# Four middle steps of each stage as a two-iteration hardware loop, in a two-layer transformer kernel

### What does this kernel compute?

```python
shift1, scale1, gate1, shift2, scale2, gate2 = split(silu(c) @ ada_w + ada_b, 6)
h = norm(x) * (1 + scale1) + shift1          # layer 0: layernorm; layer 1: rmsnorm
q, k, v = heads(h @ qkv_w + qkv_b)
# layer 0: per token, head against head (16 x 16); layer 1: q, k normed, per head token against token
x = x + gate1 * (softmax(q @ k.T / sqrt(18)) @ v @ proj_w + proj_b)
h = norm(x) * (1 + scale2) + shift2
x = x + gate2 * (gelu(h @ fc1_w + fc1_b) @ fc2_w + fc2_b)   # width 1152
```

### Which lines change?

In each attention stage the steps 1 to 4 become a loop of two iterations over the pair number `k`, with two steps in its body; in each MLP stage the steps 2 to 5 do. `eng.Fori` is a loop in each engine's own program, with `k` in a register. Every batch number inside the body is then an expression in `k`: so are the values of the semaphore waits, the addresses in `x_sb` and `mod`, and the address of the gates in DRAM. A small helper, `held`, puts one wait value of the stacking DMAs into a register, as it is used more than once.

```diff
+def held(eng, value):
+
+    return value if isinstance(value, int) else eng.to_reg(value)
 def attention_steps(eng, step, first):
 
-    for i in range(first, 8):
+    for i in range(first, 1):
+        step(0, i)
+    with eng.Fori(0, 2) as k:
+        for i in (1, 2):
+            step(k, i)
+    for i in (5, 6, 7):
         step(0, i)
...
     step(0, -2)
     tail()
-    for i in range(-1, 7):
+    for i in (-1, 0, 1):
         step(0, i)
+    with eng.Fori(0, 2) as k:
+        for i in (2, 3):
+            step(k, i)
+    step(0, 6)
     ahead()
     step(0, 7)
...
-                made = B.n * 3 + (side + 1)
+                made = held(sp, B.n * 3 + (side + 1))
...
-                made = B.n * 3 + 3
+                made = held(sp, B.n * 3 + 3)
```

### Where does the old version spend its time?

How to read it: one execution, slowest core, us unless ns; L and a number is a source line. 1 busy time by engine, 2 the same in 40 slices (tenths; PEclk the granted TensorE clock), 3 DMA queues, 4 the chain that set the end, 5 groups by cost and what they waited for, 6 DMA issues and landing times. The chain is left out here.

```text
span 1072.9 us, 15287 instructions
## 1 busy us (share of the span) xinstructions
PE 860.4 (80%) x5592; PEld 758.6 (71%) x5592; DVE 505.7 (47%) x1103; ACT 376.3 (35%) x837; POOL 396.8 (37%) x479
## 2 busy tenths in 40 slices
PE   1687989988989894799993467778877786689997
PEld 0347888987989783799993456567666564589997
DVE  4443333334232224555567356666665553345552
ACT  2122323323233135223332235556545544323321
POOL 7122223213122112555654344335532411265653
PEclk9796676675666676899997678889888987799999
DMA  7535224133141341000200330232123204000002
GB/s 228 190 68 95 51 45 91 39 61 73 23 95 38 58 108 53 1 11 8 75 15 1 66 70 25 52 74 62 35 50 73 65 10 132 6 8 6 12 6 95
DMA packets 67739, 60.99 MB, mean 57 GB/s; under 512 B 37864, under 2 KB 52712, under 8 KB 67408
## 3 DMA queue, kind: packets, MB, share of 16 engines
q1 hardware_dynamic: 67664, 60.01, 23.6%
HBM read 26.14 MB, written 4.76 MB: 29 GB/s over the span
## 5 line engine op out<-in xcount | busy, mean ns | idle before, releaser
L1164 PE MATMUL ps<-wqkv,hs 128*128 128x288 f32 (+1 forms) x672 | 134.1, 367 | 9.9 <-DVE hs L899 3.3
L1409 PE MATMUL ps<-hs,big 128*128 128x256 f32 (+1 forms) x1008 | 129.8, 288 | 7.8 <-POOL hs L504 6.4
L1164 PEld LDWEIGHTS ps<-wqkv,hs 128*128 128x128 f32 (+1 forms) x672 | 124.2, 251 | 15.5 <-ACT y L644 5.8
L1409 PEld LDWEIGHTS ps<-hs,big 128*128 128x128 f32 (+1 forms) x1008 | 126.3, 196 | 9.0 <-issue 7.9
L530 POOL TENSOR_TENSOR o_lo<-o_y,o_hi 128x256 fp32r<-128x256 f32 x64 | 48.0, 750 | 224.5 <-DVE o_hi L983 224.5
L962 DVE TENSOR_REDUCE mx<-ps 128x2 f32<-128x512 f32 x128 | 85.7, 687 | 88.0 <-PE ps L1210 87.7
L709 ACT ACTIVATE prob<-ps 128x512 f32<-128x512 f32 x128 | 76.2, 597 | 131.3 <-PE ps L1266 130.9
L1422 PE MATMUL ps<-big,g_hi 128*128 128x288 f32 x576 | 118.6, 301 | 1.8 <-issue 1.8
L777 ACT ACTIVATE g_y<-ps 128x256 f32<-128x256 f32 x144 | 54.8, 384 | 163.2 <-PE ps L1409 156.2
L971 DVE TENSOR_REDUCE mx_tok<-ps 128x4 f32<-128x512 f32 x64 | 44.3, 692 | 127.9 <-PE ps L1223 118.1
L566 POOL TENSOR_TENSOR g_lo<-g_y,g_hi 128x768 fp32r<-128x768 f32 x48 | 88.9, 1854 | 38.6 <-DVE g_hi L1042 38.6
(11 more groups left out here) (109 smaller groups left out, 1501.6 us busy)
## 6 DMA issues: line engine op xcount, KB each, us to landing
big<-qk_hi SPq DMA_DIRECT2D x64, 252.0 KB
big<-qk_lo SPq DMA_DIRECT2D x32, 252.0 KB
ada_w<-in_ada_w SPq DMA_DIRECT2D x2, 2976.0 KB, 10.2
gate<-gates_scratch SPq DMA_DIRECT2D x32, 144.0 KB, 3.3
stage<-in_w SPq DMA_DIRECT2D x6, 576.0 KB, 6.9
stage<-in_wqkv SPq DMA_DIRECT2D x6, 432.0 KB, 6.8
stage<-in_w SPq DMA_DIRECT2D x6, 432.0 KB, 4.3
x_sb<-in_x SPq DMA_DIRECT2D x4, 576.0 KB, 8.3
```

Of the source, the lines that this page charges most:

```text
L1164: ins = pe.matmul(ps[:, bank, 0:D], hs[0:rows, B.par, a, tok], w[0:rows, b, cols], start=(n == 0), stop=(n == len(passes) - 1))
L1409: ins = pe.matmul(ps[:, BANK_F1[m % 3], 0:TOK], w1[0:rows, b, cols], hs[0:rows, B.par, a, :], start=(n == 0), stop=(n == len(passes) - 1))
```

### What were the times without the change?

| | before |
|---|---|
| time, median of 3 runs | 1073.96 us (1067.52 to 1074.71) |
| time of the profiled execution | 1074.71 us |
| its span in the profile | 1072.9 us |
| TensorE (PE) busy | 860.4 us (80%), 5592 matmuls |
| PE weight loads (PEld) busy | 758.6 us (71%) |
| VectorE (DVE) busy | 505.7 us (47%) |
| ScalarE (ACT) busy | 376.3 us (35%) |
| GpSimd (POOL) busy | 396.8 us (37%) |
| mean granted TensorE clock | 0.819 of full speed |
| instructions in the profile | 15287 |
| instruction queues q8 and q14 | 45 and 30 packets, 0.74 and 0.25 MB |

### What was predicted before the run?

The prediction took sequencer slack as the bound, with compute instructions unchanged: 4 us in layer 0's attention, 15 in layer 1's, 3 for MLPs, table loads and branches, 22 us in sum, giving 1096 us, range 1064 to 1145 us.

### Did it help?

The edit cost 0.7% of the run time.

The changed kernel took 1079.48 us (median of 10 runs, 1074.5 to 1086.28), the kernel before 1073.53 us beside it (10 runs, 1066.56 to 1077.15). The ratio is 1.007, with a 95% interval of 1.004 to 1.010: slower by about 6 us, and clear of no difference. The time lies in the range of 1064 to 1145 us, but the forecast was 1096 us, 22 us slower, and the likeliest case named was slower by over 1%.

What follows compares the result with a forecast made beforehand.

Steps and rivals of the forecast that it cites:

- the likeliest case named: Whole kernel: slower by over 1%, chance 0.64, against 0.22 for within 1% and 0.14 for faster by over 1%.
- the price of a register wait: Layer 1's attention: each register-valued wait adds 0.23 us to a TensorE-ScalarE round, from a 4.1 us issue pause over 18.
- 64 rounds between TensorE and ScalarE: Layer 1's attention: four rolled steps of 16 heads, each round lengthened by a register-valued wait, 15 us in all.
- Layer 0's attention: 4 us expected: Layer 0's looped attention steps: only hand-overs around the row of maxima grow, 1 us a step, 4 us in all.
- the slack read behind TensorE's matmuls: Layer 0's attention: TensorE busy 76.77 of 80 us, matmul groups about a microsecond, so next register values are worked out behind them.
- MLPs, table loads and branches: 3 us expected: MLPs' long matmul runs, ScalarE's added table loads in attention and the loops' branches back: 3 us together.
- That chain: Waits through the stacking DMAs, 27.6 us in 200: may stretch a little, counted in the range only.
- The strongest way to the other side: Shorter program removes two long TensorE code-wait pauses and hides register work: 1056 us; faster by over 1% had chance 0.14.

### Why was the prediction wrong in size?

The direction was right, and so was the stage: layer 1's attention, where the heads go back and forth between the engines, lost most. The kernel became 0.6 to 0.7% slower (1079.48 against 1073.53 us; ratio 1.007, interval 1.004 to 1.010), where 22 us or 2% were forecast.

The main cause of the loss that the traces place: batch numbers in registers make VectorE's program in layer 1's attention a little later (a pause of 0.13 instead of 0.03 us ahead of one cast), and from there on two of its instructions in each step run into products of GpSimd, above all the last part of the split of h (the normalized input, split into its rounded parts), which then takes 1.04 us instead of 0.56 us beside GpSimd's `o_lo` (the low part of the attention output). The four looped steps of that stage took 144.18 us before and 148.33 us after. With VectorE's program alone written out with constants, and loops on all other engines, they took 145.11 us; with a loop on VectorE alone 147.82 us; with register values but no loop at all 149.49 us. With all loops, and one wait that keeps GpSimd's `o_lo` behind the split, they took 145.52 us. So of the 4.15 us, 2.8 went when the two engines were kept apart, 2.2 of them in the splits themselves. Of the 1.3 us that were left, 0.9 us stand in the cast just ahead of the split, 0.52 instead of 0.29 us in each of the four steps, which that wait did not help. (Each stretch is read from one execution; the four kernels with the meeting lie between 147.8 and 149.5 us, the four without between 144.2 and 145.5 us. TensorE's lower clock lasted 3.4 us longer in the changed kernel's four steps than before, by estimate worth at most 1.7 us; it did not sort the eight kernels.) The two MLPs add 0.85 and 1.00 us.

The whole times do not confirm this by themselves. Against the kernel before, the kernel with register values and no loop came out 0.06% slower (interval -0.17 to 0.29%) and the one with a loop on VectorE alone 0.10% (-0.17 to 0.37%), though both have the long stretch; with the engines kept apart it was 0.09% (-0.29 to 0.47%), too wide to show the gain. The first of these intervals lies below the change's own, 0.4 to 1.0%. So the cause is shown for the stretches, and how much of it arrives at the end of the program is not.

**The step that failed: the price of a register wait.** The prediction took 64 rounds between TensorE and ScalarE at 0.23 us each, 15 us, from the pause at issue before the probability product. That pause was the wrong row: it is 4.1 us over 18 in the trace after as well, in a window that is in good part looped steps. What a register instruction takes stands in the trace after, among the records of the helper's line that makes the waits (a view of one line: minimum, median and maximum in ns):

```profile
L88 PEldq ALU_OP  x208: 32/32/42, 139.2 to 1043.9; - x104
...
L88 ACTq ALU_OP  x64: 35/35/43, 147.2 to 1045.4; - x64
L88 DVEq ALU_OP  x48: 40/40/57, 138.6 to 1045.3; - x48
L88 DVEq FUSED_REGOPS  x34: 46/53/64, 138.8 to 1038.5; - x34
```

These are the register instructions of the waits, 32 to 53 ns each; on TensorE, ScalarE and VectorE some nine in ten of all register instructions started while the engine was still busy with an instruction before. The 4.15 us are 0.065 us for each of the 64 rounds, less than a third of the price; and 2.9 us of them do not fall on the rounds, but on one place in each step, VectorE's way from the division to the next reduction (8.60 us over the four steps before, 11.53 us after).

**The hand-over that was not in the sum.** The prediction had no term for a meeting of VectorE and GpSimd. The trace before had shown that `o_lo` starts 0.06 us after the split of h ends (695.04 us, against 694.42 and 0.56 us). It looked for waits that get longer, not for an instruction that gets longer because its neighbour moved. The split took 0.56 us before and 1.04 us beside `o_lo`, in each of the four looped steps. Counted from the start of the division, the split came 0.42 us later in the step of batch 2: 0.18 us by a longer division and a pause, the rest mostly by the cast to `o_hi`, which had itself become 0.23 us longer beside GpSimd's product on `qk_row`; and `o_lo` came 0.17 us earlier, as GpSimd's products had become shorter. In the three other steps the split came 0.12 to 0.26 us later, and `o_lo` 0.34 to 0.47 us earlier: GpSimd moved more than VectorE. With registers on VectorE this cast was longer in all five kernels, in each looped step (once only 0.34 us), and in those steps of no other kernel. The Trainium skill, in "SBUF — State Buffer", section "Who interferes with whom", says that a VectorE instruction with two inputs in SBUF contends with a GpSimd instruction that reads SBUF, and that the order of issue decides which of the two is held up. The split has two inputs in SBUF and `o_lo` reads it; the lengthening by 0.48 us agrees. Which was issued first this trace does not settle: the two starts are 0.03 us apart, and the one recorded first is the one that became longer. For the cast ahead of it the recorded starts agree with that order: before, it started 0.03 us ahead of two GpSimd products, kept its 0.29 us, and they took 1.28 us; after, they started 0.06 us ahead of it and took 0.88 us, and the cast took 0.52 us. The order turned round where VectorE's pause ahead of the cast had grown by 0.1 us (from 0.03 to 0.13 us).

**Layer 0's attention: 4 us expected, none seen.** Its looped steps took 173.18 us before and 172.96 us after. That fits the slack read behind TensorE's matmuls, but does not show it: with this stage written out the stretch was 173.18, 174.15 and 175.47 us in three kernels, and with loops on all engines but VectorE it was 178.02 us. A cost of 1 or 2 us would not be seen there. The granted clock of the 80 us from 180 to 260 us is only 0.67.

**MLPs, table loads and branches: 3 us expected, 1.85 us measured, all of it in the MLPs.** The loss in layer 0's MLP stood at 1.0 us with VectorE written out, at 0.87 us without any branch, and was gone with a loop on VectorE alone. So it is register work of another engine; on which one it lies wasn't tried. All of it shows as TensorE's idle time ahead of the transposes of the normalized rows `z`, which VectorE makes from GpSimd's `rstd`. Waits in layer 0's MLP, from the first gelu of batch 2 to that of batch 7, before and then after:

```profile
PE ps L1152 <- DVE z L881: 2.5, 5, 0.5
```

```profile
PE ps L1198 <- DVE z L927: 3.3, 5, 0.8
```

In layer 1's MLP TensorE's wait for `z` is 5.2 us before and 6.2 us after. VectorE's own wait for GpSimd grew by most of it (5.4 to 6.0 us, and 9.1 to 9.8 us), which points at what comes before `rstd` or at GpSimd itself. The additional table load of ScalarE in layer 1, 1.28 us at 744.64 us, held up the exp behind it by 0.7 us, which was made up within 3 us; and with a loop on VectorE alone, where there is no such load, the stretch was long as well. In layer 1's attention the branches cost nothing that could be seen: without them the four steps were no shorter.

**Some may have come back.** From the first exp of batch 5 to the MLP's batch 2 in layer 1 the changed kernel took 148.21 us, against 149.25 us before, and 149.07 us in the kernel before with only GpSimd's wait added. But over all eight kernels this stretch was 147.05 to 150.86 us, and the two longest, 150.86 and 150.38 us, are the kernels with a loop on VectorE alone and with a loop in layer 1's attention alone. So the 1.04 us are not shown to come from the change. One part is seen: TensorE's pause for the stacking DMAs before the maxima of batch 6 was 5.08 us before and 4.72 us after. That chain, which the prediction had left to its range, did not stretch: TensorE waited 26.6 us for it from 700 to 900 us before and 26.0 us after.

**The strongest way to the other side did not come.** A shorter program was to take away two of TensorE's long pauses at issue. The program did get shorter, but the pauses before the head transposes are 15.1 us in all with the longest at 9.9 us, against 14.9 and 9.9 us before, and the longest ahead of the transposes of the normalized rows is 8.1 us, against 8.5 us. The loops did not take them away, though 0.78 MB of program were read in instead of 0.99 MB. What they wait for no run here shows.

### What carries over to other kernels?

Price sequencer work by the duration of the register instructions, tens of ns, and only where an engine goes from one short instruction to the next; behind TensorE's long groups in layer 0's attention no cost of it could be made out. Then look at what stands right beside the delayed instructions on the other engine: most of what layer 1's attention lost here was a meeting of VectorE and GpSimd that a shift of some tenths of a us brought about, and one wait on the engine with slack took that part out of the stretch. When a change is worth less than the runs scatter, take as a ruler the start of the same instruction in both traces, run a control that shows how well the ruler repeats, and do not take what it shows for a gain in the whole time until the runs show that too.

### What did the runs show of the hardware that was not expected?

- A `scalar_tensor_tensor` on VectorE (128x256, two inputs in SBUF) took 1.04 us beside a GpSimd `tensor_tensor` of 0.73 us that began with it, and 0.485 us where GpSimd held back. In the kernel before it ran beside the end of another GpSimd product on `qk_row`, and took 0.56 us: there it was GpSimd's instruction that grew, to 0.43 us from the 0.24 to 0.25 us of its like.
- A cast on VectorE (128x256, one input) took 0.52 us where a GpSimd product on `qk_row` had started 0.06 us ahead of it, and 0.29 us where it started 0.03 us ahead of the product; then the two products took 1.28 us together instead of 0.88 us.
- A loop of two iterations in each engine's own program, with steps of some 36 us, had no visible price for its branches in layer 1's attention: 148.33 us with branches and 149.49 us with the same register work and none. In the whole time the kernel without branches came out better (ratio 1.0006 against 1.007), which is open.
- The register arithmetic took 32 to 57 ns in the median, by engine and kind, and 1488 records more in the trace came with 6 us more.
- Executions of flat programs with the same instructions differed by 2.3 us in one stretch of layer 0 (173.18 and 175.47 us), and by only 0.3 us in the four steps of layer 1's attention (144.18 and 144.46 us).
